# Normalizing z's rows ahead of the head's share on ScalarE, in the sixth slot of each tile of the attention stage

### Which function is being tuned?

```python
a = jnp.tanh(jnp.einsum('ble,hde->blhd', emb, Wa_w) + Wa_b)
bg = jnp.einsum('ble,hde->blhd', emb, Wb_w) + Wb_b
...            # scan over the tokens: h = at * h + bt
Dx = emb @ D_w.T + D_b
out = (jnp.einsum('blhd,hkd->blhk', hs, C_w) + C_b) * Dx[:, :, None, :]
out = _ln(out, hn_g, hn_b)
sum_heads = (Dx + jnp.einsum('h,blhd->bld', head_w, out)) / nH
z = sum_heads @ Wout_w.T + Wout_b
u = z + _ln(z, norm_g, norm_b)
ffn = jax.nn.gelu(u @ ffn1_w.T + ffn1_b, approximate=False)
h_out = u + (ffn @ ffn2_w.T + ffn2_b)
return h_out @ proj_w.T + proj_b
```

### What does the change do?

The two lines that call `normalize_z` move ahead of `share_head` in ScalarE's list. Nothing is added or left out, and the other engines' lists stay as they are.

```diff
                 if n < HEADS:
                     keep_head(n)
+                if phase == UN and before_it is not None:
+                    normalize_z(before_it)
                 if 0 <= n - 3 < HEADS:
                     share_head(n - 3)
                 if n == 3:
                     nc.scalar.copy(f1_parts[0], f1[:]).then_inc(s["w_hi_ready"], 1)
                 if phase == 3 and n // NH + 1 < TILES:
                     mix_normalize(act, s, tile + 1)
-                if phase == UN and before_it is not None:
-                    normalize_z(before_it)
                 if phase == BASE and tile is not None:
                     keep_base(tile)
```

### Where does the old version spend its time?

One profiled execution on the slowest core, in us unless ns is written; L12 is line 12 of the kernel. 1 busy time (PEld: TensorE's weight loads), 2 busy tenths in 40 slices (PEclk: granted clock), 3 DMA queues, 4 the chain that ended last, 5 costly groups with the idle time before them and its releaser, 6 DMA issues.

```text
span 1175.2 us, 16305 instructions
## 1 busy us (share of the span) xinstructions
PE 1009.4 (86%) x4772; PEld 713.6 (61%) x4772; DVE 823.9 (70%) x2335; ACT 642.3 (55%) x1273; POOL 638.2 (54%) x751
## 2 busy tenths in 40 slices
PE   6788889997979999899987998998975678989997
PEld 5345777764557667667765555777743445656653
DVE  7775786756867887878684685776735777787661
ACT  2335566764556666676662335676735345556533
POOL 4005455445998888777563016555254776664440
PEclk9899999998999999999996899999987889999997
DMA  8576677750000000000002005778720100000000
GB/s 263 202 284 215 196 211 235 231 144 23 17 12 15 14 12 15 15 8 1 1 1 64 9 9 198 243 228 253 212 69 18 28 16 17 25 25 9 11 18 18
DMA packets 63495, 105.26 MB, mean 90 GB/s; under 512 B 7888, under 2 KB 42192, under 8 KB 63376
## 3 DMA queue, kind: packets, MB, share of 16 engines
q1 hardware_dynamic: 54320, 85.60, 22.6%
q0 software_dynamic: 9088, 18.63, 6.0%
HBM read 79.29 MB, written 26.87 MB: 90 GB/s over the span
## 4 chain that ended last, share of the span: by engine, by line
PE 48%; POOL 16%; DVE 16%; issue 10%; ACT 6%; another core or an unknown queue 1%; DMA 1%; POOLq 0%; SPq 0%; ACTq 0%; DVEq 0%
PE bank L208 5%; PE bank L455 3%; POOL wr L678 3%; PE bank L453 3%; PE bank L466 3%; PE bank L474 3%; PE bank L457 3%; PE bank L456 3%; PE bank L472 3%; PE bank L473 3%; POOL head_rstd L1398 2%; DVE spare_all L1501 2%; PE bank L1157 2%; PE bank L1212 2%; PE bank L418 2%
## 5 line engine op out<-in xcount | busy, mean ns | idle before, releaser
L622 POOL DMA_INDIRECT spare_all<-xs,list_row x156 | 157.4, 1009 | 246.0 <-DVE list_row L786 110.1
L858 DVE TENSOR_TENSOR hid_lo<-hid,hid_hi 128x512 fp32r<-128x512 f32 (+1 forms) x184 | 111.7, 610 | 72.1 <-ACT hid L559 42.7
L559 ACT ACTIVATE hid<-bank,b_up_of 128x512 f32<-128x512 f32 (+1 forms) x184 | 113.3, 626 | 7.0 <-PE bank L457 3.4
L558 ACT ACTIVATE hid_hi<-bank,b_up_of 128x512 fp32r<-128x512 f32 (+1 forms) x138 | 87.0, 630 | 54.9 <-PE bank L457 30.6
L678 POOL DMA_INDIRECT got<-ys,y_slots x80 | 84.2, 1052 | 43.8 <-DMA ys<-spare_all 25.2
L1287 ACT ACTIVATE gate_b<-bank,head_rstd 128x128 f32<-128x128 f32 x256 | 72.9, 369 | 63.9 <-POOL head_rstd L1398 63.9
L208 PEld LDWEIGHTS bank<-ident,spare_all 128*128 128x128 f32 x476 | 61.1, 151 | 68.1 <-issue 58.0
L559 ACT ACTIVATE hid<-bank,cols_sb 128x512 f32<-128x512 f32 x64 | 44.0, 687 | 98.8 <-PE bank L453 76.6
L455 PE MATMUL bank<-xh,wr 128*128 128x512 f32 (+1 forms) x184 | 79.1, 430 | 22.0 <-issue 10.9
L208 PE MATMUL bank<-ident,spare_all 128*128 128x128 f32 x476 | 78.7, 290 | 20.8 <-DVE spare_all L401 14.0
L1398 POOL TENSOR_TENSOR head_rstd<-head_var,neg_half 128x4 f32<-128x4 f32 x64 | 76.8, 1199 | 5.3
(11 more groups left out here) (335 smaller groups left out, 2735.8 us busy)
## 6 DMA issues: line engine op xcount, KB each, us to landing
wr<-wq SPq DMA_DIRECT2D x92, 512.0 KB
wq<-wr SPq DMA_DIRECT2D x16, 512.0 KB, 5.7
ys<-spare_all SPq DMA_DIRECT2D x32, 256.0 KB
got<-in_w_mlp SPq DMA_DIRECT2D x8, 512.0 KB, 5.6
xs<-spare_all SPq DMA_DIRECT2D x16, 256.0 KB, 2.6
spare_all<-xs,list_row POOLq DMA_INDIRECT x156
out_x<-X SPq DMA_DIRECT2D x8, 256.0 KB
ys<-in_x SPq DMA_DIRECT2D x1, 1920.0 KB
```

The lines of the kernel that those rows point to most:

```text
L559: nc.scalar.activation(hid[:, n % HC, 0:w], bank[up_bank(n)][:, 0:w], ACT.Gelu_apprx_tanh, bias=bias).then_inc(s["gelu_done"], 1)
L622: g.indirect_dma_start(out=xin[:, j % XIN, b], out_offset=None, in_=xs, in_offset=bass.IndirectOffsetOnAxis(ap=list_row[:, n:n + 1], axis=0))\
L858: v.tensor_tensor(hid_lo[:, q, 0:w], hid[:, n % HC, 0:w], hid_hi[:, q, 0:w].bitcast(F32), ALU.subtract).then_inc(s["lo_done"], 1)
```

### What were the times without the change?

| | |
|---|---|
| median of 3 runs | 1172.85 us (1164.11 to 1174.98) |
| the profiled execution | 1176.98 us, span 1175.2 us |
| busy over the whole span: PE, DVE, ACT, POOL | 86%, 70%, 55%, 54% |
| busy from 440 to 480 us, in the attention stage: PE, DVE, ACT, POOL | 37.92, 30.92, 26.41, 34.87 us of 40 |
| granted TensorE clock there | 1.00 |

### Did it help?

Change in run time: +0.75%.

The changed kernel takes 1181.79 us (median of 24 runs) against 1173.37 us of the kernel before (24 runs); the ratio is 1.0075, with a 95% interval of 1.0051 to 1.0100.

What follows compares the result with a forecast made beforehand. No engine alone was taken to set the pace; four lists wait for each other in turn. Gains of 0.45 to about 0.8 us a tile over 6 tiles make 3 to 5 us, so 1168 to 1170; predicted 1168.5 us, range 1160 to 1174.

Steps and rivals of the forecast that it cites:

- The normalization fits whole into ScalarE's idle time, and the share starts when head_rstd comes: Phase 5, ScalarE: the 1.65 us normalization fits into 3.05 us of idle time before the share, which starts no later.
- VectorE and TensorE are spared their waits, 12.4 and 9.9 us: VectorE's 12.4 us wait for the normalization, TensorE's 9.9 us for u; 9.9 us is the direct path's most, mostly not arriving.
- The chain from the share of phase 5 through GpSimd to the share of phase 6 stays as it is, or gets shorter: Share of phase 6 stays at head_rstd's end; head_rstd may run in less than 1.41 us, making about 0.8 us a tile.
- 0.45 us earlier: Scan of phase 7, behind head 7's b: starts 0.45 us earlier than 480.74; u's low part and up products follow.
- The sum: Gain of 0.45 us a tile, or about 0.8 with a shorter head_rstd; over 6 tiles 3 to 5 us.
- The feared case: Where head_rstd comes early, the share waits behind 1.65 us of normalization; 8 tiles lose about 0.8 us each: 1179 us.

### Why was the prediction wrong?

The prediction was 1168.5 us, 3 to 5 us faster, range 1160 to 1174. Measured: 1181.79 us, 0.75% slower than 1173.37 us. The main cause is TensorE's clock: the change lets TensorE turn u without waiting but starts the MLP's up products no earlier, so that its idle time gathers ahead of them (3.0 us where it was 0.9 us), and behind it the granted clock falls to 1.2 GHz in four tiles. With eight throw-away matmuls put into that idle time the clock stayed up, and the time from tile 1's up products to tile 6's (five tile periods) was 209.1 us instead of 215.5 us; before the change it was 206.8 us. So the clock is 6.3 us of 8.7 us. Most of the rest comes from a GpSimd instruction that a VectorE scan now holds up.

Point by point, where head_rstd is GpSimd's 1/sqrt(variance) of a head, and the share is ScalarE's scaling by it:

- *The normalization fits whole into ScalarE's idle time, and the share starts when head_rstd comes.* Right in the first five tiles (0 to 4): behind the normalization the share of phase 5 still waited 1.5 to 2.5 us for head_rstd. In the last two it was the share that waited for the normalization, 0.64 and 0.27 us beyond head_rstd's end.
- *VectorE and TensorE are spared their waits, 12.4 and 9.9 us.* Right as far as it went: TensorE's wait for u, 1.50 us in tile 3, was gone. But the wait wasn't removed, it was moved: the wait for u's low part, ahead of the up products, went from 5.8 to 14.9 us.
- *The chain from the share of phase 5 through GpSimd to the share of phase 6 stays as it is, or gets shorter.* This is the first step that failed. In tile 3 everything on VectorE came earlier, the scan of phase 6 by 1.83 us, and it now started 0.20 us ahead of head_rstd instead of behind its end. Head_rstd took 1.93 us instead of 1.41 us; the share of phase 6 came 0.76 us later and the scan of phase 7 0.32 us later, where 0.45 us earlier was forecast. With the scan made to wait for head_rstd it took 1.04 us, and the up products started 0.90 us earlier than with the change alone. The five periods then took 206.2 us, as little as before the change. The Trainium skill, "SBUF — State Buffer", section "SBUF: two separate sides", states a lock of this kind: VectorE and GpSimd share a port pair, an operation of VectorE with two SBUF inputs and one of GpSimd that reads SBUF exclude each other, and the one that starts first keeps it to its end. With the scan first the trace agrees: the scan ran from 480.38 to 481.66 us, and head_rstd, recorded from 480.58, ended 0.85 us behind the scan's end, a little less than its unhindered 1.04 us. With head_rstd first it doesn't: before the change one ran from 480.53 to 481.57 us, the scan started inside it at 480.74, and both took their usual 1.04 and 1.28 us. The price could be read before the change was made: in phase 4 a scan from 470.33 us already stood 0.21 us ahead of a head_rstd, which took 1.92 us.
- *The sum had no term for the clock.* This is the step that cost most. The profile before granted 1.00 in all of this part of the stage, and the prediction took every matmul at that rate. After, nine matmuls stood in a stretch of 3.5 us that held fourteen before. The four tile periods that open with such a stretch grew by 1.9 to 2.3 us, the two whose up products ran at the full clock by 0.60 and 0.31 us. The Trainium skill, "TensorE: Matmul & The Clock Gate", section "What's actually happening", describes a gate that passes all or half of the clock's pulses, by how busy the engine has been lately. The trace agrees with the two levels: 0.23 us and 0.43 us from one 512-column matmul to the next.
- *Slower only if the share waits behind the normalization, 1179 us.* The direction came true, but mainly by another mechanism, and that the time lies so near is luck. The feared case did occur, in two tiles instead of eight. With the change kept and the scan held back behind head_rstd, the loss at full clock in those two periods was 0.22 and 0.33 us, not 0.8 us each.

What stays open: of the 8.7 us, 2.4 us are what the kernel with the throw-away matmuls still had over the kernel before. From tile 1 to tile 4 its three periods are 0.72, 0.30 and 0.71 us longer than before, which fits the 0.73, 0.34 and 0.71 us by which the up products of tiles 2, 3 and 4 come later behind the share. The last two periods add 0.43 and 0.17 us. They fit the feared case, but the throw-away matmuls also moved tile 5's up products, where no idle time was left ahead of them, and no run tells the two apart. It is also open why the clock held in tile 0, behind as long an idle stretch.

### What carries over to other kernels?

When a wait of TensorE is removed, look for the next thing it waits for. If that comes no earlier, the idle time only moves, and what counts is whether the clock holds behind it: price the change once at either level. And when VectorE's work moves earlier beside a small GpSimd instruction on the critical chain, check which of the two starts first; here a scan that started 0.20 us ahead of it cost 0.9 us. A wait that keeps VectorE back for 1.3 us was cheaper than that overlap.

### What did the runs show of the hardware?

- The clock fell behind one idle stretch of TensorE of 3.0 us, and also when that stretch was split into 1.59 and 1.99 us with a phase of matmuls between them. It didn't fall in the first tile of the changed kernel, behind a stretch of 3.10 us (granted clock 1.00 from 356.7 to 360.2 us). The length of the last idle stretch alone doesn't say whether it falls.
- Extra matmuls in an idle stretch made a kernel faster: 1163.58 us against 1172.40 us on one chip, and 209.16 against 215.48 us over five tile periods.
- A power operation of GpSimd on 128x4 elements took 1.04 us beside an idle VectorE and 1.93 us when it came 0.20 us behind the start of a scan of 1.28 us. When the scan started 0.21 us behind the power operation, neither took longer.
